# Dummy matmuls ahead of a wait, an earlier load of modulation columns, zeroing moved between engines, and lane transposes in 64 by 64 tiles

## The diff under test

SP waits for x before it issues w_in. ACT issues the modulation columns ahead of c, zeroes one quarter of kk_prod before the condition's activation and a half after it; DVE zeroes the first quarter behind the layer-norm statistics. POOL zeroes a quarter of qk_prod before the roots, and three quarters after xn is done. Diagonals 5 to 7 of kk go to POOL, and all diagonals are written with the chunks as the inner loop. bgm moves to POOL, next to bdm, one step earlier in the qk products; the key rows wait for it and take over its factor -1; the query norms move behind the value rows; ACT's copy k_l moves forward. A matmul of `lanes_of` takes 64 rows by 64 columns instead of 128 by 64. PE's seven fills stand ahead of the wait, which is now for the value rows and not for the solve.

```diff
-    DECAY_MASK_AT = 2
+    DECAY_MASK_AT = 1
+    KK_DVE = 5
...
             sp.dma_start(x_tok[:, :, :], x.rearrange("(t p) d -> p t d", p=P)).then_inc(s_x, 16)
+            sp.wait_ge(s_x, 16)
             sp.dma_start(w_in_sb[:, :], w_in).then_inc(s_win, 16)
...
+            pool.memset(qk_prod[:, 0:NC_ALL // 4], 0.0).then_inc(s_pch, 1)
+            done[0] += 1
             root(s_var, NT, mv[:, :, 1], 0, rstd[:, :], s_rstd)
...
-            link(pool.memset(qk_prod, 0.0))
+            pool.wait_ge(s_xn, NT)
+            link(pool.memset(qk_prod[:, NC_ALL // 4:], 0.0))
...
+            k_c, q_c = (t.rearrange("p (c i) -> p i c", i=C) for t in (k_sb, q_sb))
+            kk_e, qk_e = (t.rearrange("p c e -> p e c") for t in (kk_prod, qk_prod))
+            pool.wait_ge(s_zeroed, 3)
+            pool.wait_ge(s_ksb, 1)
+            for k in range(KK_DVE, C):
+                pool.tensor_tensor(kk_e[:, k * C:C * C:C + 1, :], k_c[:, 0:C - k, :], k_c[:, k:C, :], ALU.mult).then_inc(s_kk_pool, 1)
             link(pool.memset(gdiag[:, :, :, :], 0.0))
...
-                    pool.wait_ge(s_decay, 2)
+                    pool.wait_ge(s_prep, 2)
+                    pool.tensor_tensor(bgm[:, :, :], gm[:, :, :], rows_of(brk), ALU.mult).then_inc(s_mask_k, 1)
...
-                pool.tensor_tensor(qk_prod[:, :, k * C:C * C:C + 1], q_c[:, :, k:C], k_c[:, :, 0:C - k], ALU.mult).then_inc(s_amp, 1)
+                pool.tensor_tensor(qk_e[:, k * C:C * C:C + 1, :], q_c[:, k:C, :], k_c[:, 0:C - k, :], ALU.mult).then_inc(s_amp, 1)
...
+            act.dma_start(wmod_sb[:, 0:2 * D], wmod[:, 0:2 * D]).then_inc(s_c, 16)
             act.dma_start(c_col[:, :], c).then_inc(s_c, 16)
-            act.dma_start(wmod_sb[:, 0:2 * D], wmod[:, 0:2 * D]).then_inc(s_c, 16)
...
+            act.wait_ge(s_ident, 1)
+            zero_keys(NC_ALL // 4, NC_ALL // 2)
             act.wait_ge(s_c, 32)
...
+            zero_keys(NC_ALL // 2, NC_ALL)
...
+            dve.wait_ge(s_mask_k, 1)
             dve.wait_ge(s_lanes, 1)
...
-            inverse_squared_norms(1)
-            dve.wait_ge(s_mask_k, 1)
+            dve.sem_inc(s_prep, 1)
+            dve.wait_ge(s_mask_k, 2)
...
+            dve.sem_inc(s_prep, 1)
+            inverse_squared_norms(1)
             for j in range(C - 1):
...
-                        last = pe.matmul(bank(b)[rows_a, d * L:(d + 1) * L], src[:, d::DH], ident[:, rows_a], start=True, stop=True,
-                                         tile_position=(0, a * L), skip_group_check=True)
+                        last = pe.matmul(bank(b)[rows_a, d * L:(d + 1) * L], src[rows_a, d::DH], ident[rows_a, rows_a], start=True, stop=True,
+                                         tile_position=(a * L, a * L), skip_group_check=True)
...
                 if f == 0:
-
-                    pe.wait_ge(s_wz, 1)
                     keep_warm(WARM_TRANSFERS, bank(1), gdiag[:, 0:HALF].rearrange("p n k r -> p (n k r)"))
+                if f == 0:
+
+                    pe.wait_ge(s_prep, 4)
```

More of the change, by code:

```diff
@@ L151, in adaln_block @@
         s_q_out = sem("token_queries_out")
-        s_zero_act = sem("key_products_zeroed_act")
+        s_zeroed = sem("key_products_zeroed")
         s_sq = sem("squares")
@@ L155, in adaln_block @@
         s_kk = sem("key_products")
+        s_kk_pool = sem("key_products_pool")
         s_kks = sem("key_products_summed")
@@ L160, in adaln_block @@
         s_norm = sem("inverse_norms")
-        s_decay = sem("decays_then_scaled_write_gates")
+        s_prep = sem("decays_then_write_gates_then_key_rows_then_value_rows")
         s_kl = sem("k_lanes_out")
@@ L770, in _, with zero_keys @@
         def _(act):
+            act.dma_start(wmod_sb[:, 0:2 * D], wmod[:, 0:2 * D]).then_inc(s_c, 16)
             act.dma_start(c_col[:, :], c).then_inc(s_c, 16)
-            act.dma_start(wmod_sb[:, 0:2 * D], wmod[:, 0:2 * D]).then_inc(s_c, 16)
+            def zero_keys(first, end):
+                act.activation(kk_prod[:, first:end].rearrange("p (r c) e -> p r (c e)", c=2),
+                               ident[:, :].unsqueeze(1).broadcast_to([P, (end - first) // 2, P]), ACT.Copy, scale=0.0).then_inc(s_zeroed, 1)
+            act.wait_ge(s_ident, 1)
+            zero_keys(NC_ALL // 4, NC_ALL // 2)
             act.wait_ge(s_c, 32)
@@ L799, in _ @@
             act.activation(rnorm[:, 0, :], ss[:, 0, :], ACT.Sqrt).then_inc(s_norm, 1)
+            act.wait_ge(s_prep, 3)
+            act.activation(k_l[:, :, :].rearrange("p d t -> p (d t)"), bank(3), ACT.Copy).then_inc(s_kl, 1)
             act.wait_ge(s_proj, QTOK_DONE)
@@ L803, in _ @@
             act.activation(rnorm[:, 1, :], ss[:, 1, :], ACT.Sqrt).then_inc(s_norm, 1)
-            act.activation(k_l[:, :, :].rearrange("p d t -> p (d t)"), bank(3), ACT.Copy).then_inc(s_kl, 1)
             act.wait_ge(s_lanes, 3)
@@ L1016, in _ @@
                 dve.bn_aggr(mv[:, tt, :], st6[:, tt, :]).then_inc(s_var, 1)
+            dve.memset(kk_prod[:, 0:NC_ALL // 4], 0.0).then_inc(s_zeroed, 1)
             dve.wait_ge(s_mod, 1)
@@ L1034, in _ @@
             link(dve.tensor_tensor(gm[:, :, :], dm[:, :, :, 0], a[:, :, 0:1].broadcast_to([P, N, C]), ALU.mult))
-            dve.sem_inc(s_decay, 1)
-            dve.wait_ge(s_zero_act, 1)
+            dve.sem_inc(s_prep, 1)
+            dve.wait_ge(s_zeroed, 3)
             dve.wait_ge(s_ksb, 1)
-            k_c = k_sb.rearrange("p (c i) -> p c i", i=C)
-            k_raw = bank(4).rearrange("p (c i) -> p c i", i=C)
-            for k in range(1, C):
-                dve.tensor_tensor(kk_prod[:, :, k * C:C * C:C + 1], k_raw[:, :, 0:C - k], k_c[:, :, k:C], ALU.mult).then_inc(s_kk, 1)
+            k_c = k_sb.rearrange("p (c i) -> p i c", i=C)
+            k_raw = bank(4).rearrange("p (c i) -> p i c", i=C)
+            kk_e = kk_prod.rearrange("p c e -> p e c")
+            for k in range(1, KK_DVE):
+                dve.tensor_tensor(kk_e[:, k * C:C * C:C + 1, :], k_raw[:, 0:C - k, :], k_c[:, k:C, :], ALU.mult).then_inc(s_kk, 1)
             def inverse_squared_norms(i):
@@ L1410, in _ @@
             lanes_of(3, k_tok)
-            pe.wait_ge(s_kk, C - 1)
+            pe.wait_ge(s_kk, KK_DVE - 1)
+            pe.wait_ge(s_kk_pool, C - KK_DVE)
             by_head(bank(6), lambda par: head_sel[:, par, :], lambda s: chunks_of(kk_prod, s)).then_inc(s_kks, 1)
```

14 lines of the change are left out of this document (3 added, 11 removed).

## The program it belongs to

```python
mod = (silu(c) @ wmod).reshape(8, 6, 1, -1)          # shift, scale, gate; twice
h = layernorm(x) * (1 + ca) + sa
q, k, v = l2norm(h@Wq), l2norm(h@Wk), h@Wv           # 16 heads of 8
alpha, beta = sigmoid(h@Wg + bg), sigmoid(h@Wb + bb)
for t in range(512):                                 # state S, 8 by 8 for each head
    S = a_t * (S - b_t * (S k_t) k_t^T) + b_t * v_t k_t^T
    o_t = S q_t
x = x + ga * (o @ Wout.T)
...
x = x + gb * ffn(layernorm(x) * (1 + cb) + sb)       # attention, router, 1 + 8 experts
```

## Baseline

| | us |
|---|---|
| median of 3 runs (lowest, highest) | 255.28 (254.59, 256.03) |
| the profiled execution | 255.69 |
| its slowest core, first to last instruction | 253.9 |
| its fastest core | 244.2 |
| PE busy (share of the span) | 211.6 (83%) |
| DVE busy | 172.6 (68%) |
| POOL busy | 150.6 (59%) |
| ACT busy | 113.4 (45%) |

### One profiled run, no edit

The page is one execution under the profiler, slowest core; times in us unless marked ns, Lnnn a source line. Parts: engine busy times, 40 slices in busy tenths (PEclk is TensorE's granted clock), DMA queues, the critical chain, the costliest instruction groups (busy, mean ns, idle before and its releaser), DMA issues.

```text
span 253.9 us, 3983 instructions; the slowest of 8 cores (244.2 to 253.9 us)
## 1 busy us (share of the span) xinstructions
PE 211.6 (83%) x1368; PEld 139.9 (55%) x1377; DVE 172.6 (68%) x369; ACT 113.4 (45%) x221; POOL 150.6 (59%) x236
## 2 busy tenths in 40 slices
PE   7789827999999976987637999999989739789994
PEld 6656603445764566843213444444545629689982
DVE  6786799949783626053854788778895285983991
ACT  2554320010100016143633788788789357564761
POOL 4918889976563499220041767677586253463992
PEclk9979995999999998587995999999999967979999
DMA  6200000000000000040680221012220610006101
GB/s 125 64 3 0 4 1 0 0 0 0 3 0 0 0 0 0 16 112 6 182 177 9 65 62 50 20 60 62 62 66 3 127 41 0 0 4 124 45 0 41
DMA packets 10307, 9.73 MB, mean 38 GB/s; under 512 B 1328, under 2 KB 8688, under 8 KB 10288
## 3 DMA queue, kind: packets, MB, share of 16 engines
q1 hardware_dynamic: 10000, 9.35, 15.2%
q10 hardware_dynamic: 288, 0.13, 0.2%
HBM read 8.02 MB, written 1.46 MB: 37 GB/s over the span
## 4 chain that ended last, share of the span: by engine, by line
PE 47%; DVE 20%; DMA 12%; POOL 7%; ACT 5%; issue 5%; SPq 1%; DVEq 0%; POOLq 0%; ACTq 0%
PE psum L1492 9%; POOL act_lo L745 5%; PE psum L1622 4%; PE psum L1453 4%; PE psum L1349 4%; DVE negm L1193 3%; PE psum L1636 3%; PE psum L1597 3%; PE psum L1463 3%; DMA ks<-score_rows 3%; DMA cb_first<-combine_rows 3%; DMA ex<-combine_rows 2%; DMA wmod_sb<-wmod 2%; DVE psum L1070 2%; DVE wz L1072 2%
## 5 line engine op out<-in xcount | busy, mean ns | idle before, releaser
L1193 DVE TENSOR_REDUCE negm<-psum 128x1 f32<-128x512 f32 x64 | 42.3, 689 | 14.3 <-PE psum L1597 11.7
L745 POOL TENSOR_TENSOR act_lo<-ks,act_hi 128x256 fp32r<-128x256 f32 x36 | 28.3, 808 | 20.2 <-ACT act_hi L950 20.1
L901 ACT ACTIVATE ex<-psum 128x1024 f32<-128x1024 f32 x32 | 32.4, 1021 | 11.5 <-PE psum L1622 11.3
L1597 PE MATMUL psum<-ks,qs 128*128 128x512 bf16 x56 | 22.0, 402 | 5.1 <-DMA ks<-score_rows 4.6
L1665 PE MATMUL psum<-h_hi,w_hi 128*128 128x256 f32 x72 | 22.0, 306 | 2.2 <-DVE ks L1295 2.1
L698 POOL TENSOR_TENSOR amp<-py,sh 128x1024 f32<-128x1024 f32 x6 | 15.0, 2512 | 12.9 <-PE psum L1492 5.0
L1492 PE MATMUL psum<-amp,ident 128*128 128x128 f32 (+1 forms) x64 | 22.6, 526 | 0.0
L950 ACT ACTIVATE act_hi<-ks 128x256 fp32r<-128x256 f32 x36 | 14.9, 415 | 16.3 <-DVE ks L1302 15.5
L1636 PE MATMUL psum<-ex,v_ext 128*32 128x256 f32 x256 | 20.9, 399 | 1.3 <-ACT ex L901 0.7
L1295 DVE TENSOR_TENSOR ks<-psum,ex 128x256 f32<-128x256 f32 x36 | 15.0, 418 | 9.1 <-ACT ex L939 8.9
L1666 PE MATMUL psum<-h_hi,w_lo 128*128 128x256 f32 x72 | 21.0, 292 | 0.0
(11 more groups left out here) (289 smaller groups left out, 492.5 us busy)
## 6 DMA issues: line engine op xcount, KB each, us to landing
w_raw<-w_experts SPq DMA_DIRECT2D x9, 384.0 KB, 3.4
cb_first<-combine_rows SPq DMA_DIRECT2D x8, 128.0 KB, 6.3
ex<-combine_rows SPq DMA_DIRECT2D x8, 128.0 KB, 6.1
score_rows<-parts SPq DMA_DIRECT2D x2, 288.0 KB, 3.2
qs<-score_rows SPq DMA_DIRECT2D x2, 288.0 KB, 5.4
ks<-score_rows SPq DMA_DIRECT2D x2, 288.0 KB, 6.8
score_rows<-parts SPq DMA_DIRECT2D x2, 192.0 KB, 2.9
x_tok<-x SPq DMA_DIRECT2D x1, 256.0 KB, 3.5
```

The source lines that it names most:

```text
L745: pool.tensor_tensor(act_lo[:, u % NA, :], hid[:, u % NH, :], act_hi[:, u % NA, :], ALU.subtract).then_inc(s_alo, 1)
L901: act.activation(ex[:, n % NX], psum[:, 3 + 2 * (n % 2):5 + 2 * (n % 2), :], ACT.Exp, scale=SCALE).then_inc(s_ex, 1)
L1193: dve.tensor_reduce(negm[:, w % 2, i // 2, i % 2:i % 2 + 1], ring_bank(u), AX, ALU.max, negate=True).then_inc(s_rel_dve, 1)
L1597: pe.matmul(dst, qs[:, p, tt * P:(tt + 1) * P], ks[:, g, p, :], start=True, stop=True).then_inc(s_ring, 1)
```

## Forecast, written ahead of the run

The slowest core's chain bounds the kernel: DVE's solve to 39.22 us, then PE alone, first with seven dummy fills. Solve 5.5 plus fills 6.7 give 12.2 less: 243.5 against the profiled execution, 243.1 against the median; range 239 to 247.

## On the chip

The kernel now needs 4.2% less time.

The changed kernel took 245.27 us (median of 4 runs, 243.35 to 250.29); the kernel before, on the same chips, 254.94 (253.15 to 256.03). The ratio is 0.9575, with an interval of 0.947 to 0.9679: 8 to 14 us faster. The forecast was 243.1, range 239 to 247. A later measurement of the changed kernel gave a ratio of 0.968 (0.9583 to 0.9778), 6 to 11 us. Both intervals allow a gain of 8 to 11 us. In some executions the cores of one die ran at a lower granted clock; the ratios leave these out, and where a profile had such a die, the text says which cores are read.

The account below looks back on a forecast made before the run.

Parts of the forecast that it names:

- Silu at 5.5: Start: the condition's activation on ScalarE comes at about 5.5 us, not 6.38, behind its zeroing and second table load.
- hT at 10.5: Start: hT begins at 10.5 us, not 12.53, after PE's fills and four transposes; gain 2.0 us.
- Full clock in the projections: Key and token projections run at full speed, 0.9 and 1.8 us, not 1.75 and 2.73; gain 1.9 us.
- The solve at 23.5: DVE's solve begins at 23.5 us, not 29.06: 3.9 from the start, 1.6 from moving the query norms; 5.5 less.
- Rival 1: POOL's products in the new layout take 2.0 us more, 1.7 arriving at the output factors: 244.8 us; chance 0.14.
- The fills, 6.7 forecast: PE's seven fills no longer stand between the solve and the first transfers: 6.7 us of the gain.
- Lanes: nothing: Lane transposes in tiles of 64 by 64, 2.15 us a set, might run two at once; no gain was counted.
- POOL free shortly behind the solve: POOL finishes its earlier work at 35.4 us, 1.7 after the solve, then starts its output-factor products.
- Fills at full clock: PE's seven fills start at 29.3 us without waiting for the solve and take 6.0 us at full speed, to 35.3.
- rival 3: The seven fills run at the low clock, end at 41.3: about 249 us; chance 0.06, shared with one other rival.
- Rivals 2, 5 and 6: Clock falls before projections, 245.0 to 246.8 (0.12); clock low through fills, about 262 (0.03); solve not earlier, 248.6 (0.06 shared).
- Rival 4: After 110 us the shift changes which low-clock stretches the slowest core meets: 3 to 6 us less (0.13), or more (0.02).

## Review

### Why the prediction was right, and where it was not

The time came within range, 2.2 us above the forecast, on the side forecast; the profiled execution, 243.35, stood at the 243.5 of the sum. But that the span of the slowest core fell by 12.6 us, close to the 12.2 of the sum, is two misses that offset each other, by luck: 8.6 of it came in front, not 12.2, and 4.0 behind the sums, where nothing was forecast.

**Silu at 5.5: right.** It came at 5.51, one load of 1.28 us behind the zeroing, with no drain between them. The 1380 ns of the Trainium skill would have given 6.9.

**hT at 10.5: early by 0.9, and for another reason.** The twelve passes of fills took 1.58 us on core 2, where the prediction reused 2.9 from the same core of before, so PE wasn't the limit there. The limit was x: its load took 4.4 us, not 3.5, and the statistics began at 5.26, not 4.39. The new order of the loads is not shown to be the cause: over the eight cores the statistics began at a mean of 4.5 us in both kernels. On cores 1, 3, 6 and 7 hT came at 8.93, right behind ScalarE's zeroing. The prediction had named that as a sign of being wrong and had put this zeroing down as hidden; on core 3 PE's transposes were done at 8.43, so it cost 0.4.

**Full clock in the projections: right.** 1.00 at 14 to 16. That the clock would fall later, at 28 to 32, was not foreseen. It doubled the qk sums to 3.64 us. With POOL's last qk product at 29.3, for which PE waited 0.7 us, it put the fills at 33.0, where the forecast had 29.3. That cost nothing on the path, as the fills still ended at 39.4, and the transfers' last products waited for DVE until 44.73. Core 1 shows the same: its clock stayed full, its fills began at 30.6, and its sums ended at 82.1 like those of core 3, which met the low level.

**The solve at 23.5: wrong, it began at 25.9.** This is the step that failed: "From here I write a schedule with the old durations." On core 2 the 2.4 us lie in three places.

- The mask bdm was ready at 21.8, not 20.9: 0.9. POOL makes it behind its first qk product, which ended at 20.20 where the schedule had 19.45, though POOL had begun 0.6 earlier: the new layout had made this product 0.84 longer and the key products 0.3. DVE's brk, which bgm needs, started at 18.98 and took 1.1 more, until that same product had ended; without this POOL would still have come at 20.20. The masks, 1.0 longer, cost nothing here, as hT had given back 0.9.
- The second brk took 0.9 more, and nothing else on the path ran beside it.
- From the value rows to the solve it took 1.5, not 0.85. The norms were as quick as before (0.22 and 0.55); a pause of 0.55 stands ahead of the solve's first product, in which the profile shows nothing that DVE waited for. It is there with the old loop too (0.56), and its cause stays open.

That DVE's longer rows come from POOL's work beside them is shown by the run without POOL's key products (masks 1.73 and the first brk 0.23) and by the one with its old layout (both brk 0.43 to 0.46). What POOL's own longer products cost is shown by the second, where the mask came 1.2 earlier. The forecast's number was met by the kernel without the new layout: 23.5 against 23.5 to 23.8, and an end of sums of 79.5 against 79.9 to 80.1 on the cores that weren't shut out. But that kernel had its hT at 8.9 to 9.3, more than 1 us ahead of the forecast, so there too something behind it was slower than in the schedule; its masks took 2.4, not 1.7.

**Rival 1 was true, and too small.** Its term was 2.0 us for all eleven products. Measured: 3.3 for the eight qk products (9.98 against 6.7) and 0.35 for the three key products (1.88 against 1.53 with the old loop): 3.6. The rule of the Trainium skill quoted there ("GPSIMD Engine Reference", 7. Performance pitfalls for Q7 kernels), 50% more for an element, had given an estimate of 3.4, near what was measured. But the rival looked for its effect at the wrong place. It counted POOL's lead at the output factors; the price fell ahead of the solve, on the mask that POOL makes and on DVE beside it, 1.9 us in all. At the output factors POOL, 3.0 later than forecast (38.4, not 35.4), was not waited for, since DVE's and PE's work was later too.

**The fills, 6.7 forecast.** 4.9 with the change around them and 5.7 alone. The smaller number has its reason in what is late next: the two pair sums took 3.71, not 2.78, and DVE set the last transfer at 44.73. Both times POOL's products ran beside them. Before, POOL's row began together with DVE's transfer products; now it begins 2.2 us behind them. On core 1 of the kernel before, where it began 0.8 behind, the pair sums took 3.67 already.

**Front in sum, core 2.** Forecast 79.5, measured 83.1: 2.4 from the solve, 0.9 from the pair sums, 0.3 from the last two passes (1.13 for 0.86).

**Lanes: nothing, right.** **POOL free shortly behind the solve: right in size** (2.2 behind its end, forecast 1.7), with both later. **Fills at full clock: right but for their start** (6.46 us on core 2, 6.28 where the clock was full throughout), so rival 3 didn't come. Rivals 2, 5 and 6 did not come either.

**Rival 4 came in part.** The tail of the slowest core took 158.2 us, not the 162 that it was, which the prediction had named as a sign of being wrong. The mean over the cores moved by 0.7 only: the stretch took 152.4 to 162.4 on the eight cores before and 152.5 to 158.8 after. It is short where the granted clock between 85 and 140 us was high: after, 152.5 to 155.3 on the three cores with 0.88 and 158.0 to 158.8 on the three with 0.81. Whether the shift of the tail changes that was tried once and stays open.

**What stays open.** Why DVE's pair sum gets in between POOL's products on most cores and on others not, with the same instructions and nearly the same starts (38.69 and 38.75). The pause of 0.55 us ahead of the solve. What the new order of the loads is worth by itself, which no run tried.

### What to carry to other kernels

When work moves onto POOL, look for what DVE does at that time with both inputs in SBUF: even an operation of 64 elements on the critical path can then wait until POOL's instruction ends (1.30 us for 0.23). Price a moved or re-ordered operation anew, from a row with the same strides, rather than from its old duration. And look at every core: a wait that strikes one core of eight sets the time, and the mean doesn't show it.

### What the runs showed of the hardware that was not expected

- A DVE product with both inputs in SBUF can be shut out by a whole row of POOL products, not by one. Pair sums of 128 by 512 took 5.35 to 7.31 us so, 1.0 to 2.0 where DVE got in between POOL's products, and 0.68 once POOL was done. It struck four of eight cores in one profile, two in another, one each in two more, and none in the other six with pair sums. With the pair sums shut out or left out, POOL's eight products took 9.4 to 9.5 us, and 10.3 otherwise. The section of the Trainium skill on the shared ports, cited above, speaks of a lock for one instruction. That fits brk (1.30 and 1.13); these rows go past it.
- POOL's product of 512 elements takes 2.14 us with both inputs 32 bytes apart and 1.29 with runs of tokens. On DVE the same change of layout cost little: the durations of its four key products add up to 3.22 us against 3.16 before, and all seven in a row took 3.82 us in the run that had them all there, 3.41 before.
- The twelve passes of 128 columns ahead of hT took 2.91 us on cores 2 and 3 of the kernel before and 1.58 on its other six, and 1.58 to 2.08 after, all at the full granted clock. So the prediction's 2.9 was the price of two cores, and a row of one core need not hold for the next.
- A zeroing by POOL, which reads nothing, held up DVE's normalisations (3.53 us, not 1.12), and on the one core of eight where it began behind them it did not.
